# Placing the inner tiles' work of a double feed-forward anew, and one GpSimd operation for four in its weight quantization

## What was changed

The division and the scaling back of a weight batch are one GpSimd operation of 1024 columns each (`PARTS = 1`) where they were four of 256. On VectorE and GpSimd the quantization of the first batches comes behind the last attention tile of chunk 1. In the double feed-forward ScalarE's square of the second feed-forward's tile moves behind the next tile's gate, `scale` is cut in two around `hidden_lo(1, n)` in every second iteration, and the row scales take two operations for three. The last projections and the sums of squares of the first feed-forward move up. Chunk 2's features and output parts get other places, so that its first three groups of matmuls come ahead of the second feed-forward's projection. Lines `tq, tk, tr, ts = sets_of(s)` that only name the buffers in the helpers are left out here.

```diff
...
         hid_b = [sb(f"hid_b{m}", [P, 2, N], FP16, (at_sets if m < MT // 2 else at_outt) + 4 * N * (m % (MT // 2))) for m in range(MT)]
-        outt_c = [sb("outt_c_hi", [P, KD, N], F32R, at_x3t), sb("outt_c_lo", [P, KD, N], F32R, at_x3t_b)]
+        outt_c = sb("outt_c", [P, 2, KD, N], F32R, at_sets)
+        set_c = [sb(f"set_c{i}", [P, 2, N], F32, (at_x3t, at_x3t_b)[i // 2] + 8 * N * (i % 2)) for i in range(4)]
+
+        def sets_of(s):
+
+            return set_c if s == 2 else (tq, tk, tr, ts)
+
...
         RAW = 3
-        PARTS = 4
+        PARTS = 1
         RING = 6
...
-            def square_sums(f, first_column=0):
+            def project_second(k):
+
+                wait_hid(1, k)
+                for t in range(NT):
+                    last = project_tile(1, k, t)
+                last.then_inc(FF_SECOND["pr_done"], 1)
+
+            def square_sums(f):
...
                 for t in range(NT):
-                    column = first_column + t
-                    last = pe.matmul(ps[3][:, column:column + 1], acc_of(f)[:, t * P:(t + 1) * P], ones[:], start=True, stop=True)
+                    last = pe.matmul(ps[3][:, t:t + 1], acc_of(f)[:, t * P:(t + 1) * P], ones[:], start=True, stop=True)
                 last.then_inc(ss_done, 1)
...
                     k = m - MT
-                    project(0, m - BEHIND)
                     unit(1, m - BEHIND, 0)
+                    if k < 2:
+                        project(0, MT - BEHIND + 2 * k), project(0, MT - BEHIND + 2 * k + 1)
                     if k == 0:
...
                         pe.wait_ge(xt_lo, at(KD, 2, k - 1))
+                    if k == 2:
+                        pe.wait_ge(ss_read, 1)
                     transpose_x(2, (k,), lambda k: ps[3])
                     unit(1, m - BEHIND, 1)
+                    if k == 1:
+                        pe.wait_ge(xt_hi, at(KD, 2, k))
+                        pe.wait_ge(xt_lo, at(KD, 2, k))
+                        square_sums(0)
...
                 pe.wait_ge(xt_lo, 3 * KD)
-                square_sums(0)
-                half = range(MT // 2)
-                for k in half:
+                for g in range(3):
+                    pe.wait_ge(fin_x, at(NT, 0, g))
+                    group(2, g, start=True)
+                square_sums(1)
+                pe.wait_ge(FF_SECOND["silu_done"], MT)
+                pe.wait_ge(FF_SECOND["h_done"], MT)
+                for k in range(KD):
                     wait_hid(1, k)
                     for t in range(NT - 1):
-                        if k == 0 and t == 0:
-                            pe.wait_ge(FF_SECOND["silu_done"], MT)
-                            pe.wait_ge(FF_SECOND["h_done"], MT)
                         project_tile(1, k, t)
-                pe.wait_ge(ss_read, 1)
-                square_sums(1, NT)
                 pe.wait_ge(ss_read, 2)
-                for k in half:
+                for k in range(KD):
                     project_tile(1, k, NT - 1).then_inc(FF_SECOND["pr_done"], 1)
-                for g in range(NG):
-                    if g < 4:
+                for k in range(KD, MT // 2):
+                    project_second(k)
+                for g in range(3, NG):
+                    if g == 3:
                         pe.wait_ge(fin_x, at(NT, 0, g))
...
                     group(2, g, start=True)
-                    k = MT // 2 + g
-                    if k < MT:
-                        wait_hid(1, k)
-                        for t in range(NT):
-                            last = project_tile(1, k, t)
-                        last.then_inc(FF_SECOND["pr_done"], 1)
+                    if MT // 2 + g - 3 < MT:
+                        project_second(MT // 2 + g - 3)
                 for k in range(KD):
...
+                tq, tk, tr, ts = sets_of(s)
                 for part, (te, trl) in enumerate(((tq, tr), (tk, ts))):
...
                     act.wait_ge(qkv_done, at(NG, s, g))
-                    if part == 0 and s == 2 and j < 2:
-                        act.wait_ge(FF_SECOND["pr_done"], MT // 2)
+                    if part == 0 and s == 2 and j == 0:
+                        act.wait_ge(FF_MAIN["up_done"], MT)
+                        act.wait_ge(FF_SECOND["up_done"], MT)
+                    if part == 0 and s == 3 and j == 0:
+                        act.wait_ge(out_done, 3 * NT)
                     if part == 0 and not (start and s == 0 and j < 2):
...
                 if j == 0 and s == 2:
-                    act.wait_ge(FF_MAIN["up_done"], MT)
-                    act.wait_ge(FF_SECOND["up_done"], MT)
+                    act.wait_ge(FF_SECOND["pr_done"], MT // 2)
                 if j == 0 and s == 3:
...
                     act.wait_ge(out_done, NT * s)
-                act.activation(outt_of(s, 0)[:, j], tr[:, j % 2], ACT.Copy).then_inc(att_hi, 1)
+                act.activation(outt_of(s, 0)[:, j], sets_of(s)[2][:, j % 2], ACT.Copy).then_inc(att_hi, 1)
...
                 cast(4), out_hi(1, 1), features(1, 3, True)
-                cast(5), out_hi(1, 2), x3_hi(0), turn(0), turn(1), out_hi(1, 3)
+                cast(5), out_hi(1, 2), x3_hi(0), out_hi(1, 3), turn(0), turn(1)
                 for b in (0, 1):
...
                     first, last, n = TURNED[m][0], TURNED[m][-1], m - BEHIND
-                    hidden_gate(1, m), put_half(first, 0), hidden_hi(1, m)
+                    hidden_gate(1, m), put_half(first, 0)
+                    if n > 0:
+                        hidden_square(2, n - 1)
+                    hidden_hi(1, m)
                     if last > first:
...
                         put_half(last, 1)
-                    hidden_square(2, n)
                     for b in TURNED[m]:
...
                     n = m - BEHIND
-                    hidden_gate(2, n), split_x(2, (m - MT,), lambda k: ps[3]), hidden_hi(2, n), hidden_square(2, n)
+                    hidden_gate(2, n), hidden_square(2, n - 1), split_x(2, (m - MT,), lambda k: ps[3]), hidden_hi(2, n)
+                hidden_square(2, MT - 1)
                 features(2, 0, True), features(2, 1, True), out_hi(2, 0), features(2, 2, True)
...
                 f = s - 1
-                rstd("f", f)
+                if s > 1:
+                    rstd("f", f)
                 x1_of = x1_last if do.last else x1
...
                 norm_x(0), numden(0, 0), norm_x(1), numden(0, 1), numden(0, 2), numden(0, 3)
-                numden(1, 0), numden(1, 1), finish_x1(0), numden(1, 2), norm_x1(1)
-                divide(0), divide(1), numden(1, 3), scale_back(0), divide(2), scale_back(1), divide(3)
-                scale_back(2), divide(4), scale_back(3), rstd("2", 1), divide(5), finish_x1_rows(1, x1_b)
+                numden(1, 0), numden(1, 1), finish_x1(0), numden(1, 2), norm_x1(1), numden(1, 3)
+                divide(0), divide(1), scale_back(0), divide(2), scale_back(1), divide(3)
+                scale_back(2), divide(4), rstd("2", 1), scale_back(3), divide(5), finish_x1_rows(1, x1_b)
                 for m in range(BEHIND):
...
                 for m in range(MT - BEHIND, MT):
+                    if m == MT - 1:
+                        rstd("f", 0)
                     add_square(1, m)
...
-                wb = PLACES[b][0]
+                if b < NBATCH:
+                    scale_sums(b), scale_rest(b)
+
+            def scale_sums(b):
+
+                if b < NBATCH:
+                    dve.wait_ge(q_wb, 2 * (b + 1))
+                    dve.tensor_reduce(grs[:, b % RING], PLACES[b][0][:].rearrange("p (g e) -> p g e", e=GROUP), AX_X, ALU.add,
+                                      apply_absolute_value=True).then_inc(q_sum, 1)
+
+            def scale_rest(b):
+
+                if b >= NBATCH:
+                    return
                 sums, scales = grs[:, b % RING], gsc[:, b % RING]
-                dve.wait_ge(q_wb, 2 * (b + 1))
-                dve.tensor_reduce(sums, wb[:].rearrange("p (g e) -> p g e", e=GROUP), AX_X, ALU.add,
-                                  apply_absolute_value=True).then_inc(q_sum, 1)
                 dve.wait_ge(q_sum, b + 1)
...
                 dve.tensor_tensor(bound, row_max[:, pair, 0], row_max[:, pair, 1], ALU.mult).then_inc(q_bound, 1)
-                dve.wait_ge(q_bound, 3 * i + 1)
-                dve.tensor_scalar(power, bound, LEADING_BIT, None, ALU.mult).then_inc(q_bound, 1)
-                dve.wait_ge(q_bound, 3 * i + 2)
-                dve.tensor_tensor(rest, power, bound, ALU.subtract).then_inc(q_bound, 1)
-                dve.wait_ge(q_bound, 3 * i + 3)
-                dve.tensor_tensor(power, power, rest, ALU.subtract).then_inc(q_grow, 1)
+                dve.wait_ge(q_bound, 2 * i + 1)
+                dve.scalar_tensor_tensor(rest, bound, LEADING_BIT, bound, ALU.mult, ALU.subtract).then_inc(q_bound, 1)
+                dve.wait_ge(q_bound, 2 * i + 2)
+                dve.scalar_tensor_tensor(power, bound, LEADING_BIT, rest, ALU.mult, ALU.subtract).then_inc(q_grow, 1)
```

(94 more changed lines are left out.)

## The program it belongs to

```python
def attention(x, W_qkv, W_out):              # linear attention with running sums
    q, k, v = split(x @ W_qkv.T, 3)          # 16 heads of 32, phi(x) = elu(x) + 1
    q, k = phi(q), phi(k)
    out = q * cumsum(k * v) / (q * cumsum(k) + 1e-9)     # along the sequence
    return out @ W_out.T * 32 ** -0.5

def ffn(x, w_gate_up, w_proj):
    # both weights: w to bf16, for each group of 64: scale = mean(|w|),
    # q = clip(round(w / scale), -1, 1); used as w + (q * scale - w), in bf16
    gate, up = split(x @ wq_gu.T, 2)
    return rms_norm(silu(gate) * up) @ wq_p.T

x = x + layernorm(attention(layernorm(x), W_qkv, W_out))  # x: 4 x 1024 x 512, float32
x = x + layernorm(ffn(layernorm(x), w_gate_up, w_proj))   # 2048 hidden features
```

## Where the time went without the edit

| what | value |
|---|---|
| median of 3 runs | 1240.16 us |
| the profiled execution | 1242.1 us, span 1239.8 us |
| busy: TensorE, VectorE, ScalarE, GpSimd | 1110.7, 793.0, 442.6, 551.2 us |
| mean granted TensorE clock | 0.963 of full |
| from 100 to 195 us of the span (end of chunk 1's attention, first inner tiles): TensorE, VectorE, GpSimd busy | 50.25, 78.95, 66.07 of 95 us |
| the same stretch, granted clock | 0.77 |
| L1137, GpSimd, one sum of squares | 1.28 us mean |
| L1381, L1387, VectorE, hidden value and its low part | 0.68, 0.82 us mean |
| L1252, VectorE, `diff`, in a stretch where GpSimd is idle (at 164.41 us) | 0.69 us |
| VectorE, `scale(0)` and `scale(1)`, before the last reciprocal but one of chunk 1 | 109.73 to 115.28 us |
| VectorE, `ternary(0)` and `scale(2)`, before the last reciprocal | 128.01 to 130.45 us |
| VectorE, `ternary(1)`, before the last output product | 133.70 to 134.44 us |
| VectorE, `scale(3)`, before the last low part | 135.04 to 139.15 us |

### One profiled run, no edit

How to read it: one execution, slowest core, us unless ns; L and a number is a source line. 1 busy time by engine, 2 the same in 40 slices (tenths; PEclk the granted TensorE clock), 3 DMA queues, 4 the chain that set the end, 5 groups by cost and what they waited for, 6 DMA issues and landing times. The chain is left out here.

```text
span 1239.8 us, 14664 instructions
## 1 busy us (share of the span) xinstructions
PE 1110.7 (90%) x5315; PEld 663.7 (54%) x5376; DVE 793.0 (64%) x1248; ACT 442.6 (36%) x752; POOL 551.2 (44%) x612
## 2 busy tenths in 40 slices
PE   6995468887899959899999999999999999899997
PEld 6774334443445747444864477445854486454443
DVE  5999777778633676872687348843886278625423
ACT  4332055544541211443234422442234313333332
POOL 1546667778931254424343424441543344315322
PEclk9997689899999979999999999999999999899999
DMA  7020132111003002100210011000210020000000
GB/s 263 1 68 9 60 119 85 52 52 43 1 1 103 1 0 68 35 1 1 68 35 1 1 35 68 1 1 1 68 35 1 1 69 1 34 1 1 34 1 34
DMA packets 29079, 44.98 MB, mean 36 GB/s; under 512 B 1360, under 2 KB 9552, under 8 KB 29008
## 3 DMA queue, kind: packets, MB, share of 16 engines
q1 hardware_dynamic: 29008, 44.05, 11.0%
HBM read 34.60 MB, written 9.44 MB: 36 GB/s over the span
## 5 line engine op out<-in xcount | busy, mean ns | idle before, releaser
L516 PE MATMUL bank<-x3t,wgu_t 128*128 128x512 f16 x1536 | 353.1, 383 | 11.6 <-ACT ht L922 7.9
L1137 POOL TENSOR_TENSOR acc<-acc,ht 128x512 f32<-128x512 f32 x105 | 134.7, 1282 | 275.4 <-ACT ht L956 275.2
L516 PEld LDWEIGHTS bank<-x3t,wgu_t 128*128 128x128 bf16 x1536 | 149.2, 99 | 195.3 <-ACT ht L922 12.8
L552 PE MATMUL bank<-wproj_t,hid 128*128 128x512 bf16 x840 | 202.6, 381 | 6.4 <-ACT x3t_b L907 3.5
L1381 DVE TENSOR_TENSOR ht<-ht,bank 128x512 f32<-128x512 f32 x112 | 76.2, 680 | 176.2 <-PE bank L516 132.5
L497 PE MATMUL bank<-xnt,wqkv_hi 128*128 128x512 f32 x672 | 170.5, 396 | 4.9 <-DVE xnt L1394 3.3
L1085 POOL TENSOR_TENSOR tk<-tq,ts 128x512 f32<-128x512 f32 x32 | 65.2, 2037 | 183.4 <-DVE ts L1314 183.4
L552 PEld LDWEIGHTS bank<-wproj_t,hid 128*128 128x128 f16 x896 | 87.5, 98 | 107.1 <-issue 4.7
L497 PEld LDWEIGHTS bank<-xnt,wqkv_hi 128*128 128x128 f32 x672 | 126.4, 190 | 32.3 <-issue 4.3
L946 ACT ACTIVATE hid<-ht 128x512 f16<-128x512 f32 x112 | 70.5, 630 | 181.7 <-DVE ht L1381 181.7
L1387 DVE TENSOR_TENSOR hid<-ht,hid 128x512 f16<-128x512 f32 x112 | 91.5, 817 | 61.2 <-ACT hid L946 60.6
(11 more groups left out here) (148 smaller groups left out, 1511.9 us busy)
## 6 DMA issues: line engine op xcount, KB each, us to landing
raw_q<-in_L_ffn_w_gate_up_dram SPq DMA_DIRECT2D x32, 256.0 KB, 2.8
xn<-in_L_attn_x_dram SPq DMA_DIRECT2D x7, 1024.0 KB, 5.3
out_dram<-xn SPq DMA_DIRECT2D x7, 1024.0 KB, 8.8
x<-in_L_attn_x_dram SPq DMA_DIRECT2D x6, 1024.0 KB, 6.5
raw_q<-in_L_ffn_w_proj_dram SPq DMA_DIRECT2D x16, 256.0 KB, 3.0
raw_a<-in_L_attn_W_qkv_dram SPq DMA_DIRECT2D x4, 768.0 KB, 8.6
xn<-in_L_attn_x_dram SPq DMA_DIRECT2D x4, 256.0 KB, 3.3
raw_out<-in_L_attn_W_out_dram SPq DMA_DIRECT2D x1, 1024.0 KB, 13.1
```

What stands on the lines that cost most here:

```text
L516: last = pe.matmul(bank[:], wgu_t[:, k, first_row:first_row + P], x[:, part, k], start=(n == 0), stop=(n == 2 * KD - 1))
L552: last = pe.matmul(bank[:], hid_of(f, part, k)[:, t * P:(t + 1) * P], wproj_t[:, k], start=(k == 0 and part == 0), stop=(k == MT - 1 and p ...
L1137: pool.tensor_tensor(acc[:], acc[:], ht_of(f)[:, m % 2], ALU.add).then_inc(q["acc_done"], 1)
```

## Forecast, written ahead of the run

It took VectorE and GpSimd, which exclude each other, to hold the kernel up more than TensorE's work. 7 + 6 - 2 + 3 = 14 us off 1240.16 gave a forecast of 1227 us, range 1213 to 1243.

## Measured

Change in run time: -1.1%.

The kernel after takes 1226.93 us (median of 4 runs, 1225.82 to 1228.56) where the kernel before takes 1240.3 us (median of 4); the ratio is 0.989, with a 95% interval of 0.9873 to 0.9907.

The account below looks back on a forecast made before the run.

Parts of the forecast that it names:

- so little can be had: Inner loop: operations adding to about 27 of the 27.8 us leave little to win, 1 us per double iteration.
- 6 us for the loop: Inner loop: new orders remove the 4.56 us wait once per double iteration, up to 27 us, counted as 6 in all.
- GpSimd's 19 us: One double iteration of the feed-forward: six quantizing operations (13.9 us) and four sums (5.1).
- VectorE's excluding 8 us: One double iteration of the feed-forward: VectorE's operations that exclude GpSimd, put at some 8 us.
- 2 us for one operation in place of four: GpSimd's quantization: VectorE may wait up to 2.3 us instead of 0.58; charged as a 2 us loss.
- Saves nearly nothing on GpSimd: GpSimd's quantization: one operation for four hardly shortens GpSimd's own work, four quarters being 2.32 us.
- The prediction's way to the slower side: VectorE's dependent small operations each wait for whole 2.3 us operations, giving about 1251 us; chance of slower 0.19.
- Front, 7 us: Chunk 1's last tile: quantization goes behind it, projection starts 12.8 us earlier, but VectorE's work remains; 7 us won.
- 3 us for the third attention: Third attention, 11.46 us stall on the fourth tile: first tile starts earlier, later groups hardly; 3 us won.

## Afterwards

### Why the prediction was right, and where its terms were wrong

The prediction forecast 1227.0 us and 1226.93 were measured, but it hit the sum by luck, through errors that cancel. (Its terms give 1226.2, which it put as 1227.) It added 7 us for the front, 6 for the loop's orders and 3 for the third attention, and took 2 off for the size. The profile of the kernel after with GpSimd's quarters put back splits this: against before it reaches the loop 6.6 us earlier (188.40 for 195.01), its loop is 12.4 us shorter (140.7 for 153.1), and the rest is 0.3 us longer. Going from there to whole batches costs 5.7 us of span, and 4.1 us by the medians (1222.87 to 1226.93).

**The main cause of the gain is the order of work in the double feed-forward's loop,** which became 11.3 us shorter, where the whole span became 13.0 us shorter. In the kernel before, VectorE scales a weight batch between the value and the low part of the second feed-forward's hidden tile; ScalarE's square waits for the low part, and behind the square stand the next gate and the copy-out of a turned half, for which TensorE idles (4.56 us in one double iteration). The change cuts this chain on both engines, and the wait at that half is 0.38 us; but the row scales now hold up the next value, and TensorE waits 2.55 us one half later. Over the loop its waits for copies out fell from 22.8 to 14.4 us, and its granted clock rose from 0.93 to 0.96 of full. With VectorE's orders and row scales alone put back the kernel took 1240.96 us, 0.1% below the kernel before beside it, which is within noise; TensorE then waits 8.0 us for VectorE's subtraction `diff`, for 2.4. With ScalarE's square alone put back it took 1233.12 us, against 1226.93 us with both new.

**Step that failed: "so little can be had", 6 us for the loop.** It was 12.4 at quarters. The prediction read the wait rightly, but capped its worth by adding GpSimd's 19 us and VectorE's excluding 8 us to about 27 us per double iteration. At quarters and in the new order two double iterations took 43.4 us (199.39 to 242.79, between starts of projections), 21.7 us each, so the 27 us were no floor; the whole loop is six of them and took 140.7 us, 23.4 us each. The 8 us were VectorE's recorded durations, 0.69 us for an operation on 512 columns; GpSimd's quarters lasted 1.06 us at the most in the kernel before and 1.13 with the new order, for 0.61 alone, so by an estimate from these times such an operation held it up for about 0.5. It also named only the square as what the wait hangs on; the larger share lay in VectorE's order, where `diff` now comes ahead of the low part.

**Term mis-sized: 2 us for one operation in place of four.** It was 4.1. In the profiles the loop begins 2.7 us later, takes 1.1 us longer, and the rest 1.9 us longer; the last two are no more than executions of the same code differed by (about 1 us in the loop, 3 behind it). "Saves nearly nothing on GpSimd" was wrong, four took 2.32 us and one takes 1.91; but GpSimd was not what ended the waits, and VectorE's operations waited longer: it was busy 127.0 us of the loop for 117.2 (whole batches and quarters, same orders). The prediction's way to the slower side was real: with the size alone changed the kernel before went to 1255.74 us. There the loop became 11.6 us longer, TensorE's waits for `diff` growing from 0.3 to 7.1 us and those for copies out from 22.8 to 26.7. In the new order the row scales still hold TensorE up, but the size leaves 1.1 us of loop: waits for copies out grew by 6.2 us (8.2 to 14.4), and those for `diff` shrank by as much (8.4 to 2.4). Why they trade so evenly was not tried.

**Front, 7 us:** right as a mechanism and near in size: 6.6 us at quarters, of which the whole batches take 2.7 back. With the old front in the kernel after it took 1230.83 us, 3.9 us more. The projection starts 12.1 us earlier, but VectorE had only been idle 16 of 95 us there, and the quantization that was moved now stands behind it: from the projection to the loop VectorE is busy 59.0 of 63.0 us, for 39.7 of 54.8 before.

**Step that failed: 3 us for the third attention.** With that part put back the kernel took 1226.91 us, the same. The prediction saw the shorter stall and did not charge what the earlier groups cost: TensorE now waits 4.07 us for the first feed-forward's last addition ahead of them, and its granted clock is 0.93 of full in the 24.4 us after that. What ends the stall is unchanged: the fourth tile stands behind GpSimd's normalization of chunk 3, for which GpSimd idles 13.83 us (13.84 before).

The Trainium skill, page "SBUF — State Buffer", section "Who interferes with whom", says that VectorE and GpSimd share one pair of ports as an exclusive lock that is held for the whole instruction. This case's traces agree: an operation of VectorE on two columns lasted 1.75 us beside GpSimd's 1.91 us, and 0.53 us beside its quarters.

### What to carry to other kernels

- When a stall's last link is a copy on an in-order engine, write down what stands ahead of it there, and ahead of that on the next engine. Cutting it on two engines was worth more than the two cuts alone. Then read the stalls again: what held the chain up may have moved one step on.
- Engines that exclude each other are not bounded by the sum of their recorded durations, and a longer operation on the one is paid in the other's waits: make large what nobody waits for, and try the size alone before keeping it.
- A stall that becomes shorter is no gain until the times at which the work before it starts have been compared as well; and a total that comes out right says nothing of its terms.

### What the runs showed of the hardware

- GpSimd's multiplication of bf16 columns by a broadcast took 1.90 us for 1024 columns at once and 2.32 us in four: about 0.14 us for each further instruction.
- A waiting VectorE operation does not always get the next turn. In the kernel before, L1252 started at 181.36, and lasted 4.02 us while GpSimd ran five operations one after the other up to 184.83; with the new order and quarters the same operation lasted 4.01 us at 299.12; elsewhere VectorE got in between two quarters (1.09 us).
- One operation in place of four cost 15 us in one order of the work and 4 us in another.
